# Head stage: where the next group's statistics and its normalization stand

**Profiler page.** One profiled execution on the slowest core, in us unless ns is written; L12 is line 12 of the kernel. 1 busy time (PEld: TensorE's weight loads), 2 busy tenths in 40 slices (PEclk: granted clock), 3 DMA queues, 4 the chain that ended last, 5 costly groups with the idle time before them and its releaser, 6 DMA issues.

```text
span 985.4 us, 18631 instructions
## 1 busy us (share of the span) xinstructions
PE 897.1 (91%) x5433; PEld 765.0 (78%) x5433; DVE 753.2 (76%) x2717; ACT 781.2 (79%) x1581; POOL 654.7 (66%) x560
## 2 busy tenths in 40 slices
PE   4777689999999999999999967789999999999997
PEld 2766568888888888888888766577777788777896
DVE  4698866666666666666689999888887888888885
ACT  2699787777777777777766569898889988988996
POOL 3377536555555555555566746788788888888896
PEclk9799999999999999999999979999999999999999
DMA  7141000000000000000000022100001100000000
GB/s 204 47 130 51 1 2 1 1 1 1 1 1 1 1 2 1 1 1 1 1 1 22 12 65 76 36 15 26 27 25 40 32 26 25 26 27 26 26 26 23
DMA packets 48138, 25.36 MB, mean 26 GB/s; under 512 B 2851, under 2 KB 47606, under 8 KB 48038
## 3 DMA queue, kind: packets, MB, share of 16 engines
q1 hardware_dynamic: 46768, 23.44, 8.3%
q10 hardware_dynamic: 1078, 0.53, 0.2%
q0 software_dynamic: 192, 0.20, 0.1%
HBM read 18.92 MB, written 4.19 MB: 23 GB/s over the span
## 4 chain that ended last, share of the span: by engine, by line
PE 48%; POOL 21%; DVE 11%; ACT 10%; issue 8%; DMA 1%; SPq 0%; DVEq 0%; POOLq 0%; ACTq 0%
PE ps L1098 11%; PE ps L1100 11%; PE ps L1099 11%; POOL edges L418 10%; PE ps L1151 6%; POOL gT_all L411 6%; POOL edges L411 4%; PE ps L1130 3%; ACT work L780 3%; DVE bn L448 2%; PE ps L1243 1%; ACT work L826 1%; DMA hT_all<-in_L_gnn_w_ih 1%; DVE mv L454 1%; ACT hT_all L907 1%
## 5 line engine op out<-in xcount | busy, mean ns | idle before, releaser
L386 POOL TENSOR_TENSOR work<-hT_all,work 128x512 f32<-128x512 f32 x80 | 120.8, 1510 | 174.1 <-ACT work L872 174.1
L1098 PE MATMUL ps<-split,gru_w 128*128 128x512 f32 x480 | 195.2, 407 | 1.4 <-DVE split L596 1.4
L1100 PE MATMUL ps<-split,gru_w 128*128 128x512 f32 x480 | 188.1, 392 | 0.0
L1099 PE MATMUL ps<-split,gru_w 128*128 128x512 f32 x480 | 187.2, 390 | 0.0
L1243 PE MATMUL ps<-hT_all,edges 128*128 128x128 f32 x1024 | 141.1, 281 | 11.3 <-ACT edges L961 11.1
L1243 PEld LDWEIGHTS ps<-hT_all,edges 128*128 128x128 f32 x1024 | 125.4, 191 | 22.4 <-ACT edges L961 20.0
L418 POOL TENSOR_TENSOR edges<-edges,small 128x512 f32<-128x512 f32 x128 | 134.3, 1050 | 10.8 <-DVE small L713 10.8
L390 POOL TENSOR_TENSOR work<-work 128x512 f32<-128x512 f32 x80 | 129.4, 1618 | 6.3
L708 DVE TENSOR_REDUCE small<-edges 128x4 f32<-128x512 f32 x128 | 86.9, 679 | 40.9 <-ACT edges L955 40.5
L619 DVE SCALAR_TENSOR_TENSOR work<-ps,gate_b,work 128x512 f32<-128x512 f32 x80 | 60.1, 751 | 72.0 <-ACT work L864 71.9
L596 DVE TENSOR_TENSOR split<-hT_all,split 128x512 fp32r<-128x512 f32 x80 | 72.6, 908 | 51.1 <-ACT split L847 51.1
(11 more groups left out here) (171 smaller groups left out, 2288.8 us busy)
## 6 DMA issues: line engine op xcount, KB each, us to landing
gT_all<-in_adj SPq DMA_DIRECT2D x32, 256.0 KB, 2.9
x_all<-in_x SPq DMA_DIRECT2D x16, 256.0 KB, 3.3
work<-in_adj SPq DMA_DIRECT2D x16, 256.0 KB, 2.8
out_x<-x_all SPq DMA_DIRECT2D x16, 256.0 KB, 2.6
gru_w<-split SPq DMA_DIRECT2D x64, 4.0 KB
gru_w<-gru_w SPq DMA_DIRECT2D x64, 4.0 KB
hT_all<-in_L_gnn_fp_w ACTq DMA_DIRECT2D x1, 512.0 KB, 9.1
hT_all<-in_L_gnn_fc_w SPq DMA_DIRECT2D x1, 512.0 KB, 9.4
```

Source lines behind the costliest of these rows:

```text
L386: pool.tensor_tensor(flat(diff[:, b]), hT_all[:, g], flat(cand_n[:, b]), ALU.subtract).then_inc(c_d, 1)
L1098: pe.matmul(ps[:, bank], hi, split[:, b, src], start=start, stop=False)
L1099: pe.matmul(ps[:, bank], lo, split[:, b, src], start=False, stop=False)
L1100: return pe.matmul(ps[:, bank], hi, split[:, b, src + 1], start=False, stop=stop)
```

**Old kernel.**

| | us |
|---|---|
| median of 3 runs | 985.82 |
| the profiled execution | 987.23 |
| its span | 985.4 |
| TensorE busy | 897.1 (91%) |
| ScalarE busy | 781.2 (79%) |
| VectorE busy | 753.2 (76%) |
| GpSimd busy | 654.7 (66%) |
| granted clock of TensorE, mean | 0.986 |

**Reference program.**

```python
h = jnp.maximum(_layernorm(x, axis=-1), 0.0)
feat_proj = (h @ fc_w + fc_b).reshape(bs, n, HEADS, dim).transpose(0, 2, 1, 3)
q = feat_proj @ q_w + q_b
k = feat_proj @ k_w + k_b
masked = q + jnp.swapaxes(k, -1, -2) + (1.0 - adj_mat[:, None]) * NEG
attn = jax.nn.softmax(jax.nn.leaky_relu(masked, negative_slope=0.01), axis=-1)
out = (attn @ feat_proj).transpose(0, 2, 1, 3).reshape(bs, n, HEADS * dim)
out = jax.nn.sigmoid(out @ fp_w + fp_b + h)
x = x + out
```

**Patch.** The statistics of group g + 3 stay in tick 1, but aggregation and the addition of eps, now `variance_e`, go to tick 2; the power goes from tick 2 to tick 3, the shift from tick 4 to tick 6. The normalization goes from ticks 5 and 6 of the same group to ticks 0 and 2 of the group after.

```diff
@@ gpsimd, head loop
-                if h == 2 and 0 <= g < NG - 3:
+                if h == 3 and 0 <= g < NG - 3:
                     pow_e(g + 3)
@@ vector, def stats_e
                     last = dve.bn_stats(bn_e[:, b, j], x_all[:, g, j])
                 last.then_inc(le_bn, 1)
+
+            def variance_e(g):
+
+                b = g % 2
                 dve.wait_ge(le_bn, g + 1)
                 back(dve, le_nmr, g - 1)
                 for j in range(GW):
...
@@ vector, head loop
                 if h == 1 and 0 <= g < NG - 3:
                     stats_e(g + 3)
-                if h == 4 and 0 <= g < NG - 3:
+                if h == 2 and 0 <= g < NG - 3:
+                    variance_e(g + 3)
+                if h == 6 and 0 <= g < NG - 3:
                     shift_e(g + 3)
@@ scalar, head loop
-                if h == 5 and 0 <= g < NG - 3:
-                    apply_e(g + 3, (0, 1))
-                if h == 6 and 0 <= g < NG - 3:
-                    apply_e(g + 3, (2, 3))
+                if h == 0 and 0 < g < NG - 2:
+                    apply_e(g + 2, (0, 1))
+                if h == 2 and 0 < g < NG - 2:
+                    apply_e(g + 2, (2, 3))
```

More of the change, by code:

```diff
@@ L700, in _ @@
                   (1, [(-3, constant_rows), (2, ln_stats(D_PH, lambda g, b: dve.wait_ge(c_x2, g + 1))), (-5, relu_add), (0, add_self),
-                       (1, ln_shift(D_PH, True)), (-6, once(stats_e)), (-8, once(shift_e)), (-10, once(low_hT)), (-12, once(low_kq)),
-                       (-14, once(lambda g: stats_e(1))), (-16, once(lambda g: shift_e(1)))]))
+                       (1, ln_shift(D_PH, True)), (-6, once(stats_e)), (-6, once(variance_e)), (-8, once(shift_e)), (-10, once(low_hT)), (-12, once(low_kq)),
+                       (-14, once(lambda g: stats_e(1))), (-14, once(lambda g: variance_e(1))), (-16, once(lambda g: shift_e(1)))]))
             def sums(u):
@@ L754, in _ @@
                     stats_e(2)
+                    variance_e(2)
                 if t == 1:
```

**Outcome.** Change in run time: -2.8%.

The kernel went from 985.75 us (median of 5 runs, 983.91 to 986.83) to 957.07 us (955.69 to 958.32): a ratio of 0.972, 95% interval 0.9706 to 0.9734, 28.7 us less. The prediction was 974 us, with 966 to 982. It had the direction, and less than half of the size.

What follows compares the result with a forecast made beforehand. No engine alone was taken to set the pace; the gains of 12.4 and at most 11.7 us don't add up, capped by TensorE's idle 1.13 us a group. Less 0.2 us, 0.93 x 13 = 12 us: 974 us, range 966 to 982.

Steps and rivals of the forecast that it cites:

- The normalization waits 0.95 us for the output sum of the same tick: Ticks 5 and 6: ScalarE's wait for VectorE's output sum goes, 0.95 us in each of 13 groups, 12.4 us.
- Statistics in one piece cost at most 0.9 us in a group: VectorE's 1.83 us of statistics in one tick, parted, free GpSimd's 0.90 us wait: at most 0.9 us x 13 = 11.7 us.
- Two ticks gain a load: Ticks 0 and 2 each take a 0.88 us pair of activations; 0.2 us a group given back.
- VectorE's wait for the rounded keys and queries: Tick 3: pair in tick 2 delays rounding 0.88 us; with tick 0's pair, +0.81 x 13 = 10.5 us, about 996 us; slower 0.05.
- the ceiling: Head stage: the gain can't exceed TensorE's idle time, 2.56 of 50 us, 1.13 us a group, 14.7 us over 13 groups.

**Why the prediction was wrong.**

The main cause of the 28.7 us: in the head stage ScalarE needs about 19.4 us of work in each group of four graphs, and before the change it also waited 2.3 us for VectorE, 0.92 us for the output sum and 1.38 us for the maxima behind the statistics, so a group took 22.03 us. The change takes both waits away, and a group takes 19.70 us; 2.33 us in 12 groups are 28 us.

That these waits of ScalarE are what counts was shown by runs that left parts of them. With only the wait for the output sum gone (a fifth buffer for the normalized tiles, nothing moved) the kernel took 971.84 us and a group 20.95 us, with 1.38 us of waiting left. With both pairs of activations of the normalization in ticks 4 and 5 of the following group, away from the statistics, it took 971.2 us, again with 1.38 us left; with one of them in tick 2 in place of 4, 964.45 us, with 0.62 us left. With the pairs in ticks 0 and 2 and the statistics left as they were it took 957.68 us, with none left.

Point by point:

- The normalization waits 0.95 us for the output sum of the same tick, in 13 groups, 12.4 us in all. Right in mechanism, and near in size: 12 groups waited, 11.0 us in all, and the fifth buffer alone brought 15.0 us (from 986.8 us, the kernel before on the same chip, to 971.84); between the spans of the two profiled executions it is 11.9 us.
- Statistics in one piece cost at most 0.9 us in a group, by GpSimd's wait for the reciprocal behind them, 11.7 us in all. Read from the wrong engine. The trace of before has, 0.8 us further on, ScalarE's wait of 1.36 us for the maxima of the same tick, 16.5 us over the stage. GpSimd's wait doesn't set the pace: with one pair moved from tick 4 to tick 2 it stayed at 10.9 us over the stage, ScalarE's fell from 16.5 to 7.4 us, and the kernel went from 971.2 to 964.45 us. Parting the statistics alone brought 20.5 us (986.8 to 966.3), as the wait for the output sum was halved with it.
- Two ticks gain a load, 0.2 us a group are given back. Wrong in sign. The pairs in ticks 0 and 2 both come ahead of the leaky ReLU that waited for the maxima behind the statistics, so ScalarE works in the time in which it had idled: one pair there left 0.62 us of the 1.38, both left none (with both, VectorE was also 0.4 us earlier, its addition of eps taking 0.17 us in place of 0.58). Therefore the move of the normalization alone removes both waits and gives the whole gain, and the parting of the statistics, in its presence, gives nothing that was measured (957.68 us without it, 957.07 us with it; the intervals of the ratios overlap). VectorE's wait for the rounded keys and queries, which was feared, is 7.6 us over the stage after 7.9 us before.
- TensorE idles 1.13 us in a group, 14.7 us in all, and no more than that can go. This is the step that failed, and the one that set the number: a group lost 2.33 us, twice the ceiling. Without the ceiling, and with the 0.2 us a group still given back, the sum was 24.1 - 2.6 = 21.5 us, 964 us, 7 us from the result and just below the stated range. The rest of the miss is in the two points above: nothing was given back, and 16.5 and 11.0 us in place of 11.7 and 12.4 make 27.5 us.

TensorE's busy time isn't the work that it needs: in the head stage it was busy 143.11 of 150 us, 21.0 us in a group, before, and 149.78 of 150, 19.7 us in a group, after, with the same instructions. The timeline of the kernel before shows where the difference can come from. First a stretch with a wait behind the four transposes (L1227), then tick 2, in which TensorE waits for nothing:

```profile
805.32 0.60 PE L1227 MATMUL ps<-ident,edges 128*128 128x128 f32 x4
806.25 1.16 PE L1243 MATMUL ps<-hT_all,edges 128*128 128x128 f32 x8 [0.33 <-ACT edges L961]
...
810.44 0.39 PE L1220 MATMUL ps<-split,gru_w 128*128 128x512 f32 x1
810.67 0.60 PE L1227 MATMUL ps<-ident,edges 128*128 128x128 f32 x4
811.10 1.06 PE L1243 MATMUL ps<-hT_all,edges 128*128 128x128 f32 x8
...
812.69 0.40 PE L1220 MATMUL ps<-split,gru_w 128*128 128x512 f32 x1
```

The transposes are recorded with 0.60 us both times. Without a wait the next matmul starts 0.43 us after the first of them (810.67 to 811.10), so the records overlap, and only 0.43 us are added to the busy time; with the wait all 0.60 us are. From logits to logits that tick takes 2.25 us (810.44 to 812.69). Eight such ticks are 18.0 us, and the work for keys and queries adds 0.70 us (2.95 - 2.25 us, ticks 3 and 2), so up to 3.3 of the 22.03 us could go by this measure, not 1.13.

The Trainium skill, on the page "Perfetto Trace Analysis", section "Identifying the Most-Contended Engine", says that the busy share of matmuls is no good measure of how near TensorE is to its limit, because they are pipelined, and names the weight loads' busy share among what serves better. The traces agree: the weight loads were busy 118.53 of 150 us before (79%) and 132.44 of 150 after, 12% more, as the instructions are, while the busy time of the matmuls rose by 5%. By that share there was room, and the ceiling of 14.7 us should not have been drawn.

What stays open: whether ScalarE or TensorE sets the 19.7 us that are left. TensorE is busy without a break and ScalarE waits for its transposes (5.1 us), but ScalarE itself is busy 147.15 of 150 us; no run took work off one of them alone.

**What to carry to other kernels.**

Where all engines are 80 to 95% busy, find the one whose waits count, one for one. Busy plus idle time makes up the period on each of them, so the trace alone doesn't tell; an edit that takes away a wait of one engine and nothing else does, here a fifth buffer. A wait of another engine in the same place (here GpSimd's 0.90 us beside ScalarE's 1.36 us) undersizes the gain. Work that ScalarE had to do somewhere cost nothing in the time in which it idled anyway (a group of 19.69 us with both pairs there, 20.89 us with both outside), so try the move into that hole before parting the work that makes the hole. Don't take the idle share of TensorE as the ceiling of a gain: the shortest tick of the trace, in which it waited for nothing, gave 3.3 us a group as the most that could go, and 2.33 us went.

**What the runs showed of the hardware.**

The same matmuls showed 21.0 us of busy time in a group with waits between them (143.11 of 150 us, groups of 22.03 us), and 19.7 us nearly without (149.78 of 150 us, groups of 19.70 us).

The shift of 128x4 elements on VectorE takes 0.15 us at the least, and 0.80 us in the median of the kernel before, 1.05 us after; the addition of eps takes 0.58 us in the median of the kernel before and 0.17 us with the normalization moved alone. The timeline of before shows when the shift ends:

```profile
819.62 1.04 POOL L418 TENSOR_TENSOR edges<-edges,small 128x512 f32<-128x512 f32 x1
...
819.87 0.81 DVE L673 SCALAR_TENSOR_TENSOR nmr_e<-mv_e,rstd_e 128x4 f32<-128x4 f32 x1
```

GpSimd's operation ends at 820.66 us, VectorE's shift at 820.68 us. After, the addition of eps behaves in the same way: GpSimd's operation ends at 794.36 us, and VectorE's (793.85 us, 0.54 us) at 794.39 us:

```profile
793.32 1.04 POOL L418 TENSOR_TENSOR edges<-edges,small 128x512 f32<-128x512 f32 x1
```

It goes the other way too: in the kernel after GpSimd's scaling, 1.04 us in the lines above, takes 1.49 us where VectorE's last addition of the group stands just ahead of it:

```profile
786.02 0.76 DVE L743 SCALAR_TENSOR_TENSOR x_all<-gT_all,x_all 128x512 f32<-128x512 f32 x1
...
786.20 1.49 POOL L418 TENSOR_TENSOR edges<-edges,small 128x512 f32<-128x512 f32 x1
```

The Trainium skill, "SBUF — State Buffer", section "Who interferes with whom", has it that a VectorE instruction with two inputs in SBUF, or one in a 2-port mode, and a GpSimd instruction that reads SBUF shut each other out until the first is done. These ends agree with it; no run here was made to test it.
